# Second expert stage of a decoder: its first layer as one float32 product per block in place of three products of rounded parts

**Profile.** How to read it: one execution, slowest core, us unless ns; L and a number is a source line. 1 busy time by engine, 2 the same in 40 slices (tenths; PEclk the granted TensorE clock), 3 DMA queues, 4 the chain that set the end, 5 groups by cost and what they waited for, 6 DMA issues and landing times. The chain is left out here.

```text
span 3524.6 us, 63975 instructions
## 1 busy us (share of the span) xinstructions
PE 2950.4 (84%) x17280; PEld 1668.6 (47%) x17280; DVE 2158.7 (61%) x5015; ACT 1858.7 (53%) x3702; POOL 962.5 (27%) x1530
## 2 busy tenths in 40 slices
PE   4778868999859999999578878876999959999997
PEld 2444435555412222222144444443555538888886
DVE  4776746666456666666455656554666646666664
ACT  2433426666548888888444545453666643333332
POOL 4333323333210000000265655552344310000000
PEclk9999979999969999999788888887999979999999
DMA  4434333334246556666254454442343420000001
GB/s 92 61 56 60 54 57 84 84 83 86 56 94 120 118 118 118 117 118 126 51 66 61 62 61 61 60 57 60 84 89 86 87 58 1 1 0 0 0 0 49
DMA packets 240144, 237.58 MB, mean 67 GB/s; under 512 B 154189, under 2 KB 208463, under 8 KB 235699
## 3 DMA queue, kind: packets, MB, share of 16 engines
q1 hardware_dynamic: 197555, 170.54, 26.1%
q0 software_dynamic: 42496, 65.92, 10.9%
HBM read 85.43 MB, written 8.39 MB: 27 GB/s over the span
## 5 line engine op out<-in xcount | busy, mean ns | idle before, releaser
L994 ACT ACTIVATE f_act_out<-f_hid 128x512 f32<-128x512 f32 x1024 | 528.8, 611 | 129.9 <-PE f_hid L1172 129.0
L447 ACT ACTIVATE c_probs<-c_bank 120x512 f32<-120x512 f32 x512 | 288.7, 590 | 300.1 <-PE c_bank L757 296.6
L587 DVE TENSOR_REDUCE c_negmax<-c_bank 128x4 f32<-128x480 f32 x512 | 317.8, 649 | 140.8 <-PE c_bank L744 140.6
L1378 ACT ACTIVATE f_silu<-f_bank 128x512 f32<-128x512 f32 x256 | 151.7, 598 | 350.6 <-PE f_bank L1505 350.4
L1048 DVE SCALAR_TENSOR_TENSOR f_prod<-f_exp,f_b,f_spread 128x512 f32<-128x512 f32 x256 | 188.8, 750 | 202.7 <-PE f_exp L1180 187.0
L1180 PE MATMUL f_exp<-f_act_out,f_w 128*32 128x512 f32 x2048 | 292.3, 645 | 1.1 <-ACT f_act_out L994 1.0
L587 DVE TENSOR_REDUCE a_negmax<-a_bank 128x4 f32<-128x512 f32 x256 | 169.8, 684 | 197.5 <-PE a_bank L744 196.3
L1172 PE MATMUL f_hid<-f_h_stack,f_w 50*128 50x512 f32 x1024 | 240.5, 502 | 55.5 <-ACT f_act_out L994 55.1
L757 PE MATMUL a_bank<-stacks_q_blocks,stacks_k_stack 96*128 96x512 f32 (+1 forms) x512 | 244.9, 490 | 41.2 <-DVE a_probs L602 32.5
L744 PE MATMUL c_bank<-stacks_k_blocks,stacks_q_hi 128*128 128x480 f32 x512 | 235.6, 462 | 50.9 <-DMA stacks_k_blocks<-c_k_parts 34.5
L334 POOL DMA_DIRECT2D a_k_placed<-a_k_parts x256 | 186.6, 736 | 267.0 <-DVE a_k_parts L545 267.0
(11 more groups left out here) (220 smaller groups left out, 5851.3 us busy)
## 6 DMA issues: line engine op xcount, KB each, us to landing
f_spread<-f_scratch SPq DMA_DIRECT2D x256, 256.0 KB, 8.3
stacks_k_stack<-c_k_parts POOLq DMA_DIRECT2D x192, 120.0 KB, 3.2
stacks_q_blocks<-a_q_parts SPq DMA_DIRECT2D x512, 32.0 KB
stacks_q_blocks<-c_q_parts SPq DMA_DIRECT2D x512, 32.0 KB
stacks_k_stack<-a_k_parts POOLq DMA_DIRECT2D x96, 128.0 KB, 4.2
f_h_stack<-f_h_parts SPq DMA_DIRECT2D x96, 128.0 KB, 13.8
stacks_q_blocks<-a_q_parts POOLq DMA_DIRECT2D x256, 32.0 KB, 4.5
stacks_q_hi<-c_q_parts SPq DMA_DIRECT2D x64, 128.0 KB
```

The lines of the kernel that those rows point to most:

```text
L447: act.activation(probs[:keys, n, :], scoreT_ps[n % 2][:keys, :], ACT.Exp, scale=scale).then_inc(probs_ready, 1)
L587: dve.tensor_reduce(out=negmax[:, B.ring, :].rearrange("p (j q) -> p j q", j=4)[:, :, g * G + b], in_=score_ps[n % 2][:, 0:4 * keys].rearr ...
L994: act.activation(act_out[:, k % 16, :], hid_ps[:, k % HID_BANKS, :], ACT.Gelu).then_inc(act_ready, 1)
```

**Starting point.**

- time, median of 3 runs: 3527.8 us (3527.04 to 3528.35)
- the profiled execution: its own time, its span: 3526.27 us, 3524.6 us
- mean granted TensorE clock over the span: 0.92
- TensorE products, weight loads: 2950.4 us (84%), 1668.6 us (47%)
- VectorE: 2158.7 us (61%)
- ScalarE: 1858.7 us (53%)
- GpSimd: 962.5 us (27%)
- last stage, from its first load to the span's end: 2871.2 to 3524.6 us

**Computes.**

```python
def _L1_ffn_ref(x, norm_scale, w_router, w_up, w_down):   # 8 experts, TOP_K = 2, hidden 256
    skip = x
    xn = rms_norm(x, norm_scale)          # x is _layernorm(x) here
    scores = xn @ w_router.T
    scores_topk, idx = jax.lax.top_k(scores, TOP_K)
    weights = jax.nn.softmax(scores_topk, axis=-1)
    xf, ids = ..., idx.reshape(-1)
    up = moe_linear(xf, ids, w_up)        # row i gets W[ids[i]], 128 -> 2 * 256
    u, gate = jnp.split(up, 2, axis=-1)
    h = u * jax.nn.silu(gate)
    down = moe_linear(h, ids, w_down)     # 256 -> 128
    return jnp.sum(down * weights[..., None], axis=-2) + skip
...
x = x + _L1_ffn_ref(_layernorm(x, axis=-1), ...)
```

**Change tried.** In the last stage the first layer's block is one float32 product of the unsplit weights with the unsplit transposed input. The conversion and the subtraction that made the two weight parts at the stage's start are gone, as is ScalarE's rounded copy of the input and VectorE's subtraction, once per step each. The float32 input, which fed the router alone before, gets two buffers in turn, so ScalarE's write of it waits for the first layer of two steps ago. The order of the rest is unchanged.

```diff
--- before.py
+++ after.py
@@ -1285,14 +1285,14 @@
     with ExitStack() as ctx:
         ph = ExpertPhase(nc, ctx, "f1")
         sb, sem, live = ph.sb, ph.sem, ph.live
-        w_raw, w_hi, w_lo = sb("w_raw", [128, NE * 2 * HID]), sb("w_hi", [128, NE * 2 * HID], F32R), sb("w_lo", [128, NE * 2 * HID], F32R)
+        w_up = sb("w_up", [128, NE * 2 * HID])
         wd, wr, norm_scale = sb("wd", [128, NE, 2, EMB]), sb("wr", [128, NE]), sb("norm_scale", [128, 1])
         rank = sb("rank", [128, NE])
         eps_both = sb("eps_both", [128, 1])
         stats, mv = sb("stats", [128, 2, GF, 6]), sb("mv", [128, 2, GF, 2])
         logvar, rstd = sb("logvar", [128, 2, 2, GF]), sb("rstd", [128, 2, 2, GF])
         xn, xr = sb("xn", [128, GF, EMB]), sb("xr", [128, GF, EMB])
-        xT, x_hi, x_lo = sb("xT", [128, TOK]), sb("x_hi", [128, 2, TOK], F32R), sb("x_lo", [128, 2, TOK], F32R)
+        xT = sb("xT", [128, 2, TOK])
         shifted, keyed = (sb(n, [128, GF * NE]) for n in ("shifted", "keyed"))
         first, second, chosen = (sb(n, [128, GF * NE]) for n in ("first", "second", "chosen"))
         weights = sb("weights", [128, 2, GF * NE])
@@ -1302,11 +1302,11 @@
         gate_ps, u_ps, y_ps, misc = banks[0:2], banks[2:4], banks[4:6], banks[6]
 
         eps_made = sem("eps_made")
-        stats_seen, loaded, prepared, w_split, rest_seq = sem("stats_seen"), sem("loaded"), sem("prepared"), sem("w_split"), sem("rest_seq")
+        stats_seen, loaded, prepared, rest_seq = sem("stats_seen"), sem("loaded"), sem("prepared"), sem("rest_seq")
         stats_done, mv_done, logvar_done, rstd_done, xn_done, xr_done, skip_added = (sem(n) for n in (
             "stats_done", "mv_done", "logvar_done", "rstd_done", "xn_done", "xr_done", "skip_added"))
-        xr_transposed, xT_ready, xhi_ready, xlo_ready, logits_mm, route_seq, second_exp, weights_ready = (sem(n) for n in (
-            "xr_transposed", "xT_ready", "xhi_ready", "xlo_ready", "logits_mm", "route_seq", "second_exp", "weights_ready"))
+        xr_transposed, xT_ready, logits_mm, route_seq, second_exp, weights_ready = (sem(n) for n in (
+            "xr_transposed", "xT_ready", "logits_mm", "route_seq", "second_exp", "weights_ready"))
         gate_mm, u_mm, silu_ready, h_ready, down_mm, y_added = (sem(n) for n in (
             "gate_mm", "u_mm", "silu_ready", "h_ready", "down_mm", "y_added"))
 
@@ -1319,7 +1319,7 @@
         with nc.Block() as block:
             @block.sync
             def _(sp):
-                for dst, name in ((w_raw, "w_up"), (wd, "wd"), (wr, "wr"), (norm_scale, "norm_scale")):
+                for dst, name in ((w_up, "w_up"), (wd, "wd"), (wr, "wr"), (norm_scale, "norm_scale")):
                     sp.dma_start(dst[:], ins[f"f1_{name}"]).then_inc(loaded, 16)
                 sp.dma_start(rank[:], ins["f1_rank"].broadcast_to([128, NE])).then_inc(loaded, 16)
 
@@ -1360,9 +1360,9 @@
                     for k in range(NE):
                         if k == 1 and live(t):
                             act.wait_ge(xr_transposed, t.count(1, 1))
-                            need(act, logits_mm, t.count(1, 0))
-                            act.activation(x_hi[:, t.ring, :], misc[:], ACT.Identity, scale=norm_scale[:]).then_inc(xhi_ready, 1)
-                            act.activation(xT[:], misc[:], ACT.Identity, scale=norm_scale[:]).then_inc(xT_ready, 1)
+                            need(act, u_mm, t.count(16, -16))
+                            need(act, logits_mm, t.count(1, -1))
+                            act.activation(xT[:, t.ring, :], misc[:], ACT.Identity, scale=norm_scale[:]).then_inc(xT_ready, 1)
                         if k == 5 and (live(t) or live(t.back(-1))):
                             act.preload_act_table_set("natural_log_exp_and_others")
                             if live(t):
@@ -1446,9 +1446,6 @@
                 stats_of(Step(0, 0))
                 normalise(Step(0, 0))
                 dve.wait_ge(prepared, 1)
-                dve.tensor_copy(w_hi[:], w_raw[:]).then_inc(w_split, 1)
-                dve.wait_ge(w_split, 1)
-                dve.tensor_tensor(w_lo[:], w_raw[:], w_hi[:], ALU.subtract).then_inc(prepared, 1)
 
                 def mix(s, e):
 
@@ -1473,10 +1470,6 @@
                                 dve.wait_ge(u_mm, M.count(16, n + 1))
                                 need(dve, down_mm, M.count(NE, k - 1))
                                 dve.tensor_tensor(h[:, n % 4, :], u_ps[n % 2][:], silu[:, n % 2, :], ALU.mult).then_inc(h_ready, 1)
-                        if k == 1 and live(t):
-                            dve.wait_ge(xT_ready, t.count(1, 1))
-                            dve.wait_ge(xhi_ready, t.count(1, 1))
-                            dve.tensor_tensor(x_lo[:, t.ring, :], xT[:], x_hi[:, t.ring, :], ALU.subtract).then_inc(xlo_ready, 1)
                         if k == 3 and live(t):
                             choose_first(t)
                         if k == 4 and live(t):
@@ -1495,14 +1488,10 @@
 
             @block.tensor
             def _(pe):
-                pe.wait_ge(prepared, 2)
+                pe.wait_ge(prepared, 1)
 
                 def up(ps, s, col):
-
-                    x_h, x_l = x_hi[:, s.ring, :], x_lo[:, s.ring, :]
-                    pe.matmul(ps[:], w_hi[:, col:col + 128], x_h, start=True, stop=False)
-                    pe.matmul(ps[:], w_hi[:, col:col + 128], x_l, start=False, stop=False)
-                    return pe.matmul(ps[:], w_lo[:, col:col + 128], x_h, start=False, stop=True)
+                    return pe.matmul(ps[:], w_up[:, col:col + 128], xT[:, s.ring, :], start=True, stop=True)
 
                 def down(s, e):
                     pe.wait_ge(h_ready, s.count(16, 2 * e + 2))
@@ -1524,13 +1513,12 @@
                             last.then_inc(xr_transposed, 1)
                         if k == 2 and live(t):
                             pe.wait_ge(xT_ready, t.count(1, 1))
-                            pe.wait_ge(xhi_ready, t.count(1, 1))
                             for b in range(GF):
-                                last = pe.matmul(misc[:, b * NE:(b + 1) * NE], xT[:, b * SEQ:(b + 1) * SEQ], wr[:], start=True, stop=True)
+                                last = pe.matmul(misc[:, b * NE:(b + 1) * NE], xT[:, t.ring, b * SEQ:(b + 1) * SEQ], wr[:], start=True, stop=True)
                             last.then_inc(logits_mm, 1)
                         if live(M):
                             if k == 0:
-                                pe.wait_ge(xlo_ready, M.count(1, 1))
+                                pe.wait_ge(xT_ready, M.count(1, 1))
                             for c in range(2):
                                 n = 2 * k + c
                                 need(pe, silu_ready, M.count(16, n - 1))
```

**Predicted.** The prediction took TensorE to bound the last stage, so the time per block product counts. 3527.8 us plus 100 for longer float32 blocks, less 8 at the start, gave 3620 us, range 3606 to 3632.

**Effect.** New time over old: 1.021, so slower.

The changed kernel takes 3603.49 us (median of 4 runs, 3592.84 to 3606.98) against 3527.65 us (4 runs, 3527.04 to 3528.35): the ratio is 1.021, 95% interval 1.0188 to 1.0232. Measured once more, it took 3604.61 us beside 3526.33 us (13 runs, 3519.66 to 3531.76), ratio 1.0225 (1.0203 to 1.0247).

What follows compares the result with a forecast made beforehand.

Steps and rivals of the forecast that it cites:

- TensorE is the limit of this stage: Last stage: TensorE busy in all 300 us from 3100 to 3400 us, so time taken from VectorE and ScalarE gains nothing.
- all on the path: Last stage: 512 blocks, each 0.195 us longer, add 100 us, all of it to the kernel's time.
- 0.88 us for a float32 block, 100 us in all: Last stage, first layer: one float32 product of 128x128 by 128x512 takes 0.88 us; 512 x 0.195 adds 100 us.
- 0.89 us from the stage before: Stage before the last: eight float32 records in four side-by-side column strips take 0.89 us for 512 columns, supporting the price.
- The rounded block at 0.685 us: Last stage, kernel before: rounded products follow every 0.228 us, so a block of three takes 0.685 us; 512 blocks.
- The start: 8 us back without the weight split: Last stage's start: first transposes could begin at 2882.1 in place of 2889.8, giving 8 us back.
- The other side: a float32 record as fast as a rounded one, 3403 us: Last stage: two records at rounded speed make a block 0.456 us and the kernel 3403 us; chance of faster 0.03.

**Why the kernel became slower, and what the prediction had right and wrong.**

The main cause: TensorE sets the pace of the last stage, and one float32 product of 128x128 by 128x512 takes it 0.860 us where three products of float32r parts took 0.685 us. That is 0.175 us for each of 512 blocks, 89.6 us. The start gave back 7.7 us, a wait of TensorE that went away 3.8, and the experts that hold transposes and the router's product 1.2, which leaves the 77 us by which the stage grew. With the product alone changed, and all splitting of weights and input kept, the last stage took 738.8 us against 653.4 before, with the same 5.22 us for an expert as in the changed kernel, and the kernel 3611.9 us against 3526.3.

A rounded product takes 0.2285 us and the float32 product 0.860, which is 3.8 times as long, and 1.25 times as long as three rounded ones. The Trainium skill (FP8 and Floating Point Precision, TensorE Precision Notes) says that true float32 takes four passes through the array, high and low part of either operand with each other. The trace agrees, with 0.215 us for each of four passes; the three rounded products leave out low x low. The ratio is 1.25 and not 1.33 because a rounded product carries about 0.012 us of its own: cut into halves of 256 columns it took 2 x 0.120 us in place of 0.2285, and without that part it would take 0.217, close to the 0.215.

The prediction was 3620 us, range 3606 to 3632; the measured 3603.5 us lies 2.5 us below the range. Point by point:

- **TensorE is the limit of this stage, and work taken from VectorE and ScalarE is worth nothing there.** Right in the main. With the splitting of the input kept, the steady steps were as long as in the changed kernel (43.1 us). But in the kernel before TensorE waited about 0.28 us for silu and h once in nearly every step, and with the longer float32 blocks that wait is gone: 3.8 us that the prediction did not have, and 1.2 more in the experts with transposes and the router's product. So the step "all on the path", which let the stage grow by the full sum of its products, put a wait at nothing. Three windows that each show TensorE busy for 100 of 100 us hid it, since products overlap in the records and a short bubble stays covered; the periods of the experts (4.52, once 4.80) show it.
- **The term that was mis-sized: 0.88 us for a float32 block, 100 us in all.** It measured 0.860 us and 89.6 us. The price was scaled up from the second layer's products of 128 columns (0.222 us, 0.89 for four). With the block cut into four such products the period of an expert rose from 5.22 to 5.36 us, 0.895 us a block: the narrow ones are the dear ones. The prediction had named this and allowed for a third of it. Beside it stood 0.89 us from the stage before, of products that run side by side in four column strips. Both rows have eight records for their 0.89 us, where the new product has two; so the second was no independent witness against a cost by record, though no run tests the strips.
- **The rounded block at 0.685 us.** Right.
- **The start: 8 us back without the weight split.** Right: the first transposes came 11.0 us after the stage's first load in place of 18.7. With the split kept the stage took 738.8 us, without it 730.6 and 731.0.
- **The other side: a float32 record as fast as a rounded one, 3403 us.** It did not happen: each of the two records takes 0.43 us, where a rounded one takes 0.2285.

With the right sizes the sum is 3527.8 + 89.6 - 7.7 - 3.8 - 1.2 = 3605 us, against 3603.5 and 3604.6 us measured. Of the 16.5 us between forecast and measurement 10 are the price of the block and 5 the growth that the stage did not have. The block's price alone would have left the sum inside the range, at 3609 us. The lower bound of 3606 us is the same sum with 0.853 us for a block; it left no room for a wait that goes away beside a cheaper block, nor for the stages ahead, which alone moved the start of the last stage by up to 13 us from one profile to another (2860.5 to 2873.3 us).

**What to carry to other kernels.**

Where TensorE is the limit, compare the time of the products themselves: here three float32r products took 0.685 us and the one float32 product 0.860, and the instructions, weight loads and splitting operations that the latter saves did not make up for it. Take the price of a product from a row of the same width and the same number of records, or take a cost by record off before scaling a narrow one up: here 0.222 us for 128 columns became 0.860 and not 0.89 us for 512. For a stage that is called fully busy, compare the distances between the starts of like groups: a period that is longer once in a step can be a wait that the busy share hides, and a slower limiting engine gives it back, here 3.8 us.

**What the runs showed of the hardware.**

- Cutting the float32 products into quarters made the loop's instructions more, and TensorE stood still for about 2 us at each of the five returns of the loop, with 1.59 MB on the instruction queue against 0.70. These gaps cost 10.6 us on top of the 18 us of the narrow products. With the rounded products in halves the queue carried 0.80 MB, against 0.72 in the kernel before, and the waits of TensorE list no such gap.
- The length of a weight load's record is not its price: in the kernel with the halves load records of 0.19 us overlap and come every 0.120 us, with the products. The smallest distance seen was 0.101 us, between the router's records of 8 columns.
- The same untouched stages ended between 2860.5 and 2873.3 us in six profiles, while the last stage of the changed kernel took 730.6 and 731.0 us in two.
